# Epsilon of the first graph layer: from TensorE matmuls to a GpSimd addition on the adjacency's diagonal

## What was changed

GpSimd adds epsilon times the identity (128x128) to the diagonal square of each loaded column block, before ScalarE and VectorE split it: eight additions per graph, in graph 0 too. Layer 0 gathers from that. Layers 1 and 2 need the plain diagonal: one more load of 512 KB per graph brings the eight plain diagonal squares, and after layer 0's gather two activations and two subtractions write them over the diagonals of `adjT_hi` and `adjT_lo`. The matmuls of `eps_h` are gone. All order lists are new, made without the old ones as a start; the 19 and 2 idle matmuls at the front are gone, and of the 24 later ones 8 are left.

```diff
 SP_HEAD = [
-    "0 x 0, 0 x 1, 0 cols 0, 0 cols 1, 0 cols 2, 0 cols 3, 0 cols 4, 0 cols 5, 0 cols 6, 0 mask",
-    "0 cols 7, 0 mlpw, 0 weights, 0 rows 0, 1 x 0, 1 x 1, 0 rows 1, 0 rows 2, 1 cols 0, 0 rows 3",
+    "0 x 0, 0 x 1, 0 cols 0, 0 cols 1, 0 cols 2, 0 cols 3, 0 cols 4, 0 cols 5, 0 cols 6, 0 cols 7",
+    "0 mlpw, 0 rows 0, 0 weights, 1 x 0, 0 diag, 1 x 1, 0 rows 1, 0 rows 2, 0 rows 3, 1 cols 0",
...
 PE_HEAD = [
-    "0 warm 19, 0 eps 0, 0 warm 2, 0 gather 0 0 0, 0 gather 0 0 1, 0 eps 1, 0 gather 0 1 0",
-    "0 warm 1, 0 gather 0 0 2, 0 gather 0 1 1, 0 gather 0 0 3, 0 gather 0 1 2, 0 mlp1 0, 0 mlp1 1",
-    "0 mlp1 2, 0 mlp1 3, 0 gather 0 1 3, 0 mlp1 4, 0 mlp1 5, 0 hidT 0, 0 hidT 1, 0 mlp1 6",
+    "0 gather 0 0 0, 0 gather 0 0 1, 0 gather 0 0 2, 0 gather 0 0 3, 0 gather 0 1 0, 0 mlp1 0",
+    "0 mlp1 1, 0 mlp1 2, 0 mlp1 3, 0 gather 0 1 1, 0 gather 0 1 2, 0 gather 0 1 3, 0 warm 1",
...
 ACT_HEAD = [
-    "0 norm 0 0, 0 adj 0, 0 input 0 0, 0 norm 0 1, 0 input 0 1, 0 adj 1, 0 adj 2, 0 adj 3",
-    "0 norm 0 2, 0 input 0 2, 0 norm 0 3, 0 adj 4, 0 adj 5, 0 adj 6, 0 input 0 3, 0 adj 7",
+    "0 norm 0 0, 0 input 0 0, 0 norm 0 1, 0 input 0 1, 0 norm 0 2, 0 input 0 2, 0 norm 0 3",
+    "0 adj 0, 0 input 0 3, 0 adj 1, 0 adj 2, 0 adj 3, 0 adj 4, 0 adj 5, 0 adj 6, 0 weights 0",
...
+        def diagonal(tile):
+            flat = tile[:, :, :].rearrange("p m n -> p (m n)")
+            most = flat[:, 0:(KT - 1) * (N + P)].rearrange("p (m n) -> p m n", n=N + P)
+            return most[:, :, 0:P], tile[:, KT - 1, N - P:N].unsqueeze(1)
+
+        def diagonal_blocks():
+            blocks = adj_cols[:, 0, :].rearrange("p (m n) -> p m n", n=P)
+            return blocks[:, 0:KT - 1, :], blocks[:, KT - 1:KT, :]
...
+            def load_diag(f):
+                sp.wait_ge(adj_lo_done, nth(adj_lo_done, f, 2 if f == 0 else KT - 1))
+                sp.dma_start(adj_cols[:, 0, :].rearrange("p (m n) -> p m n", n=P), adj_diag[f, :, :, :]
+                             ).then_inc(diag_in, 16)
...
-            def eps_h(f, c):
...
-                for j in range(TC):
-                    pe.matmul(P_F[c][:, j * P:(j + 1) * P], cb[:, c * TC + j, :], eps_ident[:, :],
-                              start=(j == 0), stop=False)
...
+                if layer == 0 and quarter == 0:
+                    pe.wait_ge(x3_done, nth(x3_done, f - 1, c + 1))
+                if layer == 1 and quarter == 0:
+
+                    pe.wait_ge(adj_lo_done, nth(adj_lo_done, f, KT + 1))
...
             def adj_hi(f, m):
...
+                act.wait_ge(eps_added, nth(eps_added, f, m + 1))
...
+            def diag_hi(f):
+                act.wait_ge(diag_in, nth(diag_in, f, 16))
+                for done in ag_done:
+                    act.wait_ge(done, nth(done, f, 1))
+                for dst, src in zip(diagonal(adjT_hi), diagonal_blocks()):
+                    last = act.activation(dst, src, ACT.Copy)
+                last.then_inc(adj_hi_done, 1)
...
+            def diag_lo(f):
+                dve.wait_ge(adj_hi_done, nth(adj_hi_done, f, KT + 1))
+                for dst, src, hi in zip(diagonal(adjT_lo), diagonal_blocks(), diagonal(adjT_hi)):
+                    last = dve.tensor_tensor(dst, src, hi.bitcast(F32), ALU.subtract)
+                last.then_inc(adj_lo_done, 1)
...
+            def add_eps(f, m):
...
+                pool.wait_ge(eps_done, 1)
+                block = column_block(f, m)[:, m * P:(m + 1) * P]
+                pool.tensor_tensor(block, block, eps_ident[:, :], ALU.add).then_inc(eps_added, 1)
```

More of the change, by code:

```diff
@@ L23 @@
 SP_HEAD = [
[6 rows of a table removed]
[6 rows of a table added]
 ]
 SP_ORDER = [
[3 rows of a table removed]
[3 rows of a table added]
 ]
 SP_TAIL = [
-    "7 cols 7, 7 rows 4, 7 rows 5, 7 rows 6, 5 store 1, 6 mask, 7 rows 7, 6 store 0, 6 store 1",
+    "5 store 1, 7 diag, 7 rows 4, 7 rows 5, 7 rows 6, 7 rows 7, 6 mask, 6 store 0, 6 store 1",
     "7 mask, 7 store 0, 7 store 1",
@@ L333, in adj_preln_kernel @@
     x, adj, adjT, nodemask = t_in["x"], t_in["adj"], t_in["adjT"], t_in["nodemask"]
+    adj_diag = t_in["adj_diag"]
     B, N, D = x.shape
@@ L424, in adj_preln_kernel, with column_block @@
                       ca[:, :, :].rearrange("p t d -> p (t d)"), h[:, :]]
+        def column_block(f, m):
+            return first_cols[m] if f == 0 else adj_cols[:, m % 2, :]
+        def diagonal(tile):
[5 more added lines that the diff above has]
+            return blocks[:, 0:KT - 1, :], blocks[:, KT - 1:KT, :]
         raw = gru_work[:, :, :, :].rearrange("p a c n -> p (a c n)")
@@ L483, in adj_preln_kernel @@
         rows_in = sem("rows_in", 16 * KT)
+        diag_in = sem("diag_in", 16)
+        eps_added = sem("eps_added", KT)
         x_in = [sem(f"x_in{i}", 16) for i in range(2)]
@@ L486, in adj_preln_kernel @@
         out_stored = sem("out_stored", 32)
-        adj_hi_done = sem("adj_hi_done", KT)
-        adj_lo_done = sem("adj_lo_done", KT)
+        adj_hi_done = sem("adj_hi_done", KT + 1)
+        adj_lo_done = sem("adj_lo_done", KT + 1)
         edges_done = sem("edges_done", KT)
@@ L622, in load_cols @@
                 else:
-                    sp.wait_ge(adj_lo_done, nth(adj_lo_done, f, m - 1))
+                    sp.wait_ge(adj_lo_done, nth(adj_lo_done, f, m - 1 if m > 0 else 0))
                     sp.dma_start(adj_cols[:, m % 2, :], src).then_inc(cols_in[m % 2], 16)
+            def load_diag(f):
+                sp.wait_ge(adj_lo_done, nth(adj_lo_done, f, 2 if f == 0 else KT - 1))
+                sp.dma_start(adj_cols[:, 0, :].rearrange("p (m n) -> p m n", n=P), adj_diag[f, :, :, :]
+                             ).then_inc(diag_in, 16)
             def load_rows(f, t):
@@ L666, in load_weights @@
                        t_in["WlT"].rearrange("l e d -> e l d"))
-            run(SP_HEAD, SP_ORDER, SP_TAIL, {"x": load_x, "mlpw": load_mlp_weights, "weights": load_weights, "cols": load_cols, "rows": load_rows,
+            run(SP_HEAD, SP_ORDER, SP_TAIL, {"x": load_x, "mlpw": load_mlp_weights, "weights": load_weights, "cols": load_cols, "diag": load_diag, "rows": load_rows,
                            "mask": load_mask, "store": store})
@@ L689, in turn @@
                 return last
-            def eps_h(f, c):
-                pe.wait_ge(normed[0], nth(normed[0], f, parts(f, c)))
-                if c == 0:
-                    pe.wait_ge(eps_done, 1)
-                pe.wait_ge(x3_done, nth(x3_done, f - 1, c + 1))
-                for j in range(TC):
-                    pe.matmul(P_F[c][:, j * P:(j + 1) * P], cb[:, c * TC + j, :], eps_ident[:, :],
-                              start=(j == 0), stop=False)
             def gather(f, layer, c, quarter):
@@ L719, in gather @@
                     pe.matmul(P_F[c][:, :], fn_hi[:, m, :], adjT_hi[:, m, half(c)],
-                              start=(m == 0 and layer > 0), stop=False)
+                              start=(m == 0), stop=False)
                 if ready:
@@ L739, in mlp1 @@
                     pe.wait_ge(h_new, nth(h_new, f - 1, 2))
+                k = nth(ag_lo_done, f, 1 if t < TC else 2)
+                pe.wait_ge(ag_hi_done, k)
                 if f == 0:
@@ L747, in mlp1 @@
                     pe.matmul(mlp1_bank(f, t)[:, :], share, b1_lo, start=False, stop=False)
-                k = nth(ag_lo_done, f, 1 if t < TC else 2)
-                pe.wait_ge(ag_hi_done, k)
                 if t == 1:
@@ L948, in _ @@
             run(PE_HEAD, PE_ORDER, PE_TAIL, {
-                "eps": eps_h, "gather": gather, "mlp1": mlp1, "hidT": hid_turn, "mlp2": mlp2,
+                "gather": gather, "mlp1": mlp1, "hidT": hid_turn, "mlp2": mlp2,
                 "mlpT": mlp_turn, "turn1": h_turn1, "root": root, "conv": conv, "convT": conv_turn,
@@ L962, in adj_hi @@
             def adj_hi(f, m):
-                if f == 0:
-                    act.wait_ge(first_in[m], 16)
-                    act.activation(adjT_hi[:, m, :], first_cols[m], ACT.Copy
-                                   ).then_inc(adj_hi_done, 1)
-                    return
-                act.wait_ge(cols_in[m % 2], nth(cols_in[m % 2], f - 1, 16 * (m // 2 + 1)))
-                if m < TC:
+                act.wait_ge(eps_added, nth(eps_added, f, m + 1))
+                if f > 0 and m < TC:
                     act.wait_ge(half_gathered, nth(half_gathered, f, 0))
-                else:
+                elif f > 0:
                     for done in ag_done:
                         act.wait_ge(done, nth(done, f, 0))
-                act.activation(adjT_hi[:, m, :], adj_cols[:, m % 2, :], ACT.Copy
-                               ).then_inc(adj_hi_done, 1)
+                act.activation(adjT_hi[:, m, :], column_block(f, m), ACT.Copy).then_inc(adj_hi_done, 1)
+            def diag_hi(f):
[5 more added lines that the diff above has]
+                last.then_inc(adj_hi_done, 1)
             def norm_apply(f, j, c):
@@ L1130, in _ @@
             run(ACT_HEAD, ACT_ORDER, ACT_TAIL, {
```

(21 more changed lines are left out.)

## The computation

```python
h = maximum(layernorm(x), 0)                      # x is (8, 1024, 128), adj (8, 1024, 1024)
agg = epsilon * h + einsum('bnm,bmd->bnd', adj, h)        # layer 0
x = x + silu(rmsnorm(agg @ W1 + b1)) @ W2 + b2            # W1 128x512, W2 512x128
h = maximum(layernorm(x), 0); y = layernorm(h) * gamma + beta
x = x + h + maximum((adj @ y) @ W_rel + b_rel + y @ W_root, 0)    # layer 1
h = maximum(layernorm(x), 0); x = x + adj @ (h @ W) + bias        # layer 2
h = maximum(layernorm(x), 0)                      # layer 3: five GRU steps
for l in range(5):
    h = gru(einsum('bij,bid->bjd', adj != 0, h @ weight[l]), h)
x = x + h * mask
```

## The kernel as it stood

| what | value |
|---|---|
| median of 3 timed runs | 1183.06 us (1182.76 to 1184.02) |
| profiled execution, its own time | 1181.19 us |
| its span | 1179.4 us |
| TensorE busy | 1149.9 us (98%) |
| VectorE busy | 862.1 us (73%) |
| ScalarE busy | 685.5 us (58%) |
| GpSimd busy | 507.1 us (43%) |
| DMA, queue q1, share of 16 engines | 20.7% |

### One profiled run, no edit

How to read it: one execution, slowest core, us unless ns; L and a number is a source line. 1 busy time by engine, 2 the same in 40 slices (tenths; PEclk the granted TensorE clock), 3 DMA queues, 4 the chain that set the end, 5 groups by cost and what they waited for, 6 DMA issues and landing times.

```text
span 1179.4 us, 17354 instructions
## 1 busy us (share of the span) xinstructions
PE 1149.9 (98%) x5732; PEld 832.9 (71%) x5732; DVE 862.1 (73%) x2018; ACT 685.5 (58%) x1264; POOL 507.1 (43%) x518
## 2 busy tenths in 40 slices
PE   8889999999999999999999999999999999998997
PEld 6676777777677676776777777777767767676554
DVE  6968777788777787578785887777877768855545
ACT  6655664756547566475746666475654856544443
POOL 1523553246631466334642266324663146623332
PEclk9999999999999999999999999999999999999999
DMA  8136100251004510054001620026100340000000
GB/s 273 67 126 232 54 1 1 87 181 55 1 1 134 153 37 1 18 162 143 1 1 38 192 93 1 1 72 197 54 1 1 115 135 1 2 1 19 1 1 19
DMA packets 40056, 78.76 MB, mean 67 GB/s; under 512 B 4768, under 2 KB 23200, under 8 KB 39968
## 3 DMA queue, kind: packets, MB, share of 16 engines
q1 hardware_dynamic: 39824, 77.64, 20.7%
q10 hardware_dynamic: 144, 0.00, 0.0%
HBM read 73.44 MB, written 4.19 MB: 66 GB/s over the span
## 4 chain that ended last, share of the span: by engine, by line
PE 86%; DVE 7%; ACT 3%; issue 1%; POOL 1%; DMA 1%; SPq 0%; DVEq 0%; ACTq 0%
PE bank L862 20%; PE bank L680 10%; PE bank L684 9%; PE bank L681 9%; PE bank L688 8%; PE bank L729 7%; PE bank L719 7%; PE bank L724 7%; PE bank L698 1%; PE bank L764 1%; PE bank L761 1%; PE bank L762 1%; PE bank L799 1%; PE bank L796 1%; PE bank L795 1%
## 5 line engine op out<-in xcount | busy, mean ns | idle before, releaser
L1410 POOL TENSOR_TENSOR gru_work<-gru_work,h 128x512 f32<-128x512 f32 x80 | 105.8, 1323 | 314.7 <-ACT gru_work L1091 314.7
L1383 POOL TENSOR_TENSOR rstd<-vareps,neghalf 128x4 f32<-128x4 f32 (+1 forms) x90 | 93.3, 1037 | 199.7 <-DVE vareps L1164 198.7
L862 PE MATMUL bank<-edges,gn_hi 128*128 128x512 fp8e4 x640 | 165.1, 380 | 0.9 <-ACT gn_hi L1106 0.9
L862 PE MATMUL bank<-edges,gn_lo 128*128 128x512 fp8e4 x640 | 164.3, 379 | 0.0
L719 PE MATMUL bank<-adjT_hi,fn_hi 128*128 128x512 f32 x384 | 125.1, 407 | 1.2 <-ACT fn_hi L1007 0.7
L729 PE MATMUL bank<-adjT_lo,fn_hi 128*128 128x512 f32 x384 | 119.2, 391 | 0.7 <-DVE adjT_lo L1202 0.7
L724 PE MATMUL bank<-adjT_hi,fn_lo 128*128 128x512 f32 x384 | 119.1, 391 | 0.0
L862 PEld LDWEIGHTS bank<-edges,gn_lo 128*128 128x128 f16 x640 | 62.4, 98 | 75.8 <-DVE gn_lo L1280 1.2
L1418 POOL TENSOR_TENSOR h_lo<-h,h_hi 128x512 fp32r<-128x512 f32 x80 | 105.3, 1316 | 6.7
L680 PE MATMUL bank<-h_hi,w_hi 128*128 128x512 f32 x240 | 103.2, 430 | 2.9 <-DVE gru_work L1294 1.8
L862 PEld LDWEIGHTS bank<-edges,gn_hi 128*128 128x128 f16 x640 | 55.9, 98 | 69.2 <-issue 20.6
(11 more groups left out here) (151 smaller groups left out, 2657.8 us busy)
## 6 DMA issues: line engine op xcount, KB each, us to landing
adj_rows<-in_adj_dram SPq DMA_DIRECT2D x64, 512.0 KB, 3.6
adj_cols<-in_adjT_dram SPq DMA_DIRECT2D x58, 512.0 KB, 3.9
xb<-in_x_dram SPq DMA_DIRECT2D x16, 256.0 KB, 4.2
out_dram<-xb SPq DMA_DIRECT2D x16, 256.0 KB, 2.5
hid<-in_adjT_dram SPq DMA_DIRECT2D x2, 512.0 KB, 9.1
adj_rows<-in_adjT_dram SPq DMA_DIRECT2D x1, 512.0 KB, 6.4
sig_or_convT<-in_adjT_dram SPq DMA_DIRECT2D x1, 512.0 KB, 10.2
ca<-in_adjT_dram SPq DMA_DIRECT2D x1, 512.0 KB, 10.7
```

What stands on the lines that cost most here:

```text
L862: last = pe.matmul(P_S[c][:, :], piece[:, m, :], edges[:, g % 2, m, half(c)], start=(part == 0 and m == 0 and piece is gn_hi), stop=(part ...
L1383: pool.tensor_tensor(rstd[i][:, ts], vareps[i][:, ts], neghalf[:, ts], ALU.pow).then_inc(rstd_done[i], 1)
L1410: pool.tensor_tensor(z_t[:, c, :], z_t[:, c, :], h[:, half(c)], ALU.mult).then_inc(old_part_done, 1)
```

## Measured

About level: a run takes 0.34% more time than it did.

The change made the kernel slower: 1187.84 us median (1184.15 to 1188.49, 5 runs) against 1183.06 us (1181.99 to 1184.02, 5 runs), a ratio of 1.0034 with a 95% interval of 1.0020 to 1.0049. The profiled execution took 1187.84 us with a span of 1186.0 us; before it was 1181.19 and 1179.4 us.

What follows compares the result with a forecast made beforehand. The prediction took TensorE to bound the kernel: 1183.1 - 13.3 (epsilon calls of graphs 1 to 7) - 1 (graph 0's calls and idle matmuls) + 2.5 (graph 0's later start) = 1171.3 us. It gave 8 in 10 between 1164 and 1179.

Steps and rivals of the forecast that it cites:

- TensorE bounds the steady part: From 240 to 1020 us TensorE is busy for 779.34 of 780 us; work removed there comes off the end if operands are ready.
- the epsilon matmuls cost 0.95 us a call: On TensorE, each removed epsilon call, with its effect on the gather matmuls behind it, was priced at about 0.95 us.
- fourteen calls, all in a full pipeline: Graphs 1 to 7: removing their fourteen epsilon calls, all in a full pipeline, saves 13.3 us.
- 2.5 us of loss and 1 us of gain: Graph 0: later column blocks and a slower start add 2.5 us; two epsilon calls and idle matmuls removed save 1 us.
- ScalarE's last column block: Graph 0: ScalarE finished it at 19.75 us; new order and a GpSimd step before each block make it about 1.5 us later.
- a full TensorE hides lateness: Reason for holding the slow case unlikely: lateness from the new orders is hidden elsewhere by a full TensorE; no size given.
- The way to the slow side: New orders leave TensorE waiting 2 us per graph in the steady part, 5 us in the head: about 1190 us; slower 0.06.
- one side remark of 1 us: Graph 0's start: without its idle matmuls TensorE perhaps has a lower clock at first, 1 us more.
- 0.4 us per addition and 26 us in all: GpSimd: 64 additions of 128x128 at an estimated 0.4 us each, 26 us in all, on an engine busy for 43%.

## Looking back

### Why the prediction was wrong

I forecast 1171 us (1164 to 1179) and 90% for faster; the kernel took 1187.84 us, 0.34% slower.

The profiled spans, 1179.4 us before and 1186.0 us after, are cut here at two marks of TensorE that have the same work in front of them in both kernels, but for epsilon and idle matmuls: the first transpose of graph 0's GRU state, which ends the head, and that of graph 7's, which begins the tail. The forecast, sorted by these cuts, was 0.4 us less in the head, 11.4 us less in the middle and nothing in the tail. Measured were 10.25 us more, 7.34 us less and 3.69 us more.

**The main cause of the outcome: the new instruction lists for graph 0, with which the head took 10.25 us more, more than the middle gained.** The first transpose comes at 113.29 us instead of 103.04 us. Nearly all is lost by the first addition of the MLP's output to `x`: 54.16 us instead of 44.05 us. With graph 0's part of the lists back in the old order and no idle matmul in it, all the new work included, that addition came at 46.71 us: 7.5 us of the 10.1 us are the order's. The transpose then came at 108.91 us, and with the 45 idle matmuls back too at 105.95 to 106.31 us. In the measured time the order counts for less. With only the last gap of TensorE filled the kernel took 1184.91 us, 1.0020 of the kernel before (1.0009 to 1.0030); with graph 0's part of the lists in the old order as well, and two additions of GpSimd placed behind other steps, 1181.12 us, 0.9981 (0.9966 to 0.9995), and without idle matmuls in graph 0 1180.28 us, 0.9985 (0.9970 to 1.0000). That is 3.8 and 4.6 us.

**What held: TensorE bounds the steady part, and the epsilon matmuls cost 0.95 us a call there.** That made 1.9 us per graph; the distance from graph to graph fell from 140.34-140.41 us to 138.45-138.49 us, 1.9 us, in three of the four intervals between graph 2 and graph 6. The step "fourteen calls, all in a full pipeline" did not hold. Graph 1's two calls stand in the head, at 95.75 and 99.41 us, where TensorE has idle time. The twelve of the middle were worth 11.4 us by that price, and 7.34 us came. TensorE's idle time there rose from 3.05 us (977.18 - 974.13) to 6.33 us (969.84 - 963.51). Of these 3.3 us, 2.1 us lie at graph 7's transpose, where it waits 3.60 us for the last normalisation instead of 1.49 us, and 0.84 us are two waits for VectorE at 686 and 693 us, in the interval of 139.94 us. From graph 6's transpose to graph 7's TensorE was busy for 131.80 us instead of 133.90 us, but they lie 135.81 us apart, before 135.64 us: work taken from TensorE there came off nowhere. The last 0.8 us stay open.

**The step that failed: the head was given 2.5 us of loss and 1 us of gain, and it lost 10.25 us.** I priced it by ScalarE's last column block alone, for which I expected 1.5 us, with 1 us more for a slow start, and that block came only 0.6 us later. What I did not follow was TensorE's own list. It had interleaved the two halves of the nodes; the new one runs the first half through, so that at the first MLP product 30 instead of 42 gather matmuls are done, and the second half's sum then waits behind an edge block and the plain diagonal on VectorE (`ag_lo` 1.92 us late, and 2.7 us of work behind it at half clock). I took the diff's new orders as neutral because a full TensorE hides lateness. In graph 0 TensorE is not full: even before, it was busy for 89.6 of 103 us, and without its idle matmuls for 79.2 us. The way to the slow side that I had named, at 0.06, gives 1190 us and so comes near the measured time, but by other terms: it had 5 us of waits in the head and 14 us in the steady part.

**The clock was one side remark of 1 us.** In the changed kernel the granted clock was 0.50 to 0.51 (1.2 of 2.4 GHz) in three places: from 40 to 43 us, from 105 to 108 us, and from 1085 to 1091 us. At the start, up to 19.4 us, the matmul pairs came 0.86 us apart instead of 0.46 us, about 2.7 us in all; that is the spacing of the half clock, though the profile's record has 1.00 there. Each of the four stands behind idle time of TensorE, and the mean granted clock fell from 0.999 to 0.992. The Trainium skill, "TensorE: Matmul & The Clock Gate", section "What's actually happening", puts it so: "the default state is throttled, and activity releases the throttle." The traces agree: the first matmuls after 13.93 us of idleness come 0.43 us apart, and after 40 idle matmuls about 0.23 us. The last place is worth 2.6 us in the tail, 102.87 us without and 100.29 us with idle matmuls in the gap (kernel 1184.91 us, 1.0020); it took 99.18 us before, and the 1.1 us that are left stay open. But keeping the clock up where TensorE still waits for operands gives nothing: 40 idle matmuls in front gave 1186.50 us (1.0036), and the slow matmuls only moved, to the time from 24 to 27.5 us.

**GpSimd's price was half told.** I expected 0.4 us per addition and 26 us in all. The additions take 0.45 us at the least and 0.78 us in the mean, and GpSimd's busy time grew by 50 us. No run shows what that time costs by itself. What can cost is that each addition waits for its column block's DMA inside GpSimd's queue: 107.5 us of idle time in all before them. When I put graph 0's old order in front of the new one, two additions stood too early in GpSimd's list: one waited 5.30 us for its block, the GRU's split and the RMS power behind it came late, and TensorE waited 4.14 us. With the last gap filled as well, moving the two behind other steps took the kernel from 1186.28 to 1181.12 us, 5.2 us. The changed kernel itself does not have this wait.

**What stays open.** Within the head's order, the share of the halves' sequence and that of VectorE's list were not told apart. Even with head and tail put right the kernel is only 0.19% faster, where the twelve calls of the middle alone would be 1%. Its profiled execution, 3 us below its median, has a span 3.1 us shorter than before: the head is still 2.9 us longer (105.95 us), though four epsilon calls are gone from it, the middle is 6.7 us shorter and the tail 0.7 us longer. Whether the additions and the plain diagonal cost those 2.9 us was not tested. Executions of that kernel spread over 6.7 us (10 runs) and those of the kernel before, beside it, over 6.0 us (19 runs); no cause was shown.

### What to carry to other kernels

When a change comes with new instruction orders, price the orders as a change of their own, and do it in the stretches where the bounding engine has idle time (here the first graph and the last), since the steady part only shows whether the work got less. Walk the bounding engine's new list against the times at which its operands exist: which half, which quarter comes first, and how much is done when the next stage can start. An instruction that waits for a DMA should not stand in front of steps that a busy engine needs soon, however short it is.

### What was not expected of the hardware

- Short idle gaps of TensorE can be paid twice. A wait of 3.60 us and one of 1.43 us before the last GRU were followed by 6 us at half clock; with waits of 1.49 and 1.46 us in the kernel before, the clock stayed up. TensorE, kernel before:

```profile
1080.22 0.66 PE L688 MATMUL bank<-ident,ca 128*128 128x128 f32 x4 [1.49 <-ACT ca L992]
1082.34 0.66 PE L688 MATMUL bank<-ident,h 128*128 128x128 f32 x4 [1.46 <-DVE h L1315]
1082.83 1.03 PE L862 MATMUL bank<-edges,gn_hi 128*128 128x512 fp8e4 x4
1083.69 1.03 PE L862 MATMUL bank<-edges,gn_lo 128*128 128x512 fp8e4 x4
```

- GpSimd and VectorE seem to get into each other's way. In the changed kernel an `edges` operation of VectorE, 0.69 us in the median, took 1.68 us when it began beside a GpSimd product, and the GpSimd operation behind that product took 1.06 us instead of 0.62 us. VectorE's and then GpSimd's rows:

```profile
690.68 1.68 DVE L1217 TENSOR_SCALAR edges<-adj_rows 128x1024 fp8e4<-128x1024 f32 x1
```

```profile
690.51 1.29 POOL L1446 TENSOR_TENSOR gru_work<-gru_work,h 128x512 f32<-128x512 f32 x1 [2.90 <-ACT gru_work L1112]
691.77 1.06 POOL L1451 TENSOR_SCALAR h_hi<-h 128x512 fp32r<-128x512 f32 x1
```

  The Trainium skill, "SBUF — State Buffer", section "SBUF: two separate sides", says that the two share a port pair, held by one for a whole instruction while the other blocks, where VectorE's operation is in a mode with two ports, or has two SBUF inputs beside a GpSimd operation that reads SBUF. No row tells the mode of the `edges` operation, which has one input; the times fit such a block: 1.12 us pass from 690.68 to the end of GpSimd's product at 691.80, and 0.56 us remain. The `gn_lo` behind it was 0.50 us late for TensorE, in the one interval of the middle that took 139.94 us. Such operations exist in the kernel before too (1.77 us at most); what 64 more GpSimd operations add to them was not measured apart.
